# Keeping 32 of 49 blocks of x1 in SBUF from the pass of means to the last pass

### Which function is being tuned?

```python
def layer_1(x, src, dst, Wq, Wk, Wv, gamma, beta):      # x here is x1, the first layer's result
    h = jnp.maximum(_layernorm(x, axis=-1), 0.0)
    Q, K, V = ((h @ W).reshape(N, 8, 64) for W in (Wq, Wk, Wv))
    score = jnp.exp(jnp.clip(jnp.einsum('ehd,ehd->eh', K[src], Q[dst]) / 8, -5.0, 5.0))[..., None]
    wV = jax.ops.segment_sum(V[src] * score, dst, num_segments=N)
    Z = jax.ops.segment_sum(score, dst, num_segments=N)
    a = h + (wV / (Z + 1e-06)).reshape(N, 512)
    mean = jnp.mean(a, axis=0)
    var = jnp.mean(jnp.square(a - mean), axis=0)
    return x + (a - mean) * jax.lax.rsqrt(var + 1e-05) * gamma + beta
```

### Which lines change?

During `attended`, SP issues a load of block w of x1 into a new SBUF tile of 32 blocks right behind the load of block w of h1, for the first 32 blocks; these loads wait for nothing of their own. In `finish`, POOL shifts these 32 blocks in place in the new tile, and DVE adds them from there. The other 17 blocks go through the four buffers as before, except that the first four of them are loaded at the start of the pass without a wait. Arithmetic, and the number of bytes moved in all, stay the same. The declarations and the passing of the two new names are left out below.

```diff
+    KEPT_FOURS = 8
+    KEPT = KEPT_FOURS * NB
...
         def batch_norm(tag, before, gamma, beta, after):
...
+                x1_kept = sb(ctx, "x1_kept", [P, KEPT * D])
+                x1_in = sem("x1_kept_in")
...
         def attended(S1, S2, x1_kept, x1_in):
...
                             sp.dma_start(h1[:, b, :], h1_d[ds(w * P, P), :]).then_inc(h_in[b], 16)
 
-                        with sp.Fori(0, FOURS) as i:
+                        def fetch(w):
+                            sp.dma_start(x1_kept[:, ds(w * D, D)], x1_d[ds(w * P, P), :]).then_inc(x1_in, 16)
+
+                        with sp.Fori(0, KEPT_FOURS) as i:
+                            for b in range(NB):
+                                load(NB * i + b, b)
+                                fetch(NB * i + b)
+                        with sp.Fori(KEPT_FOURS, FOURS) as i:
                             for b in range(NB):
                                 load(NB * i + b, b)
                         load(WINDOWS - 1, 0)
...
                         share_of(S1, ps_1)
 
 
-        def finish(A_bc, C_bc):
+        def finish(A_bc, C_bc, x1_kept, x1_in):
             with ExitStack() as ctx:
                 x1 = sb(ctx, "x1b", [P, NB, D])
                 o = sb(ctx, "o", [P, NB, D])
...
                     @block.sync
                     def _(sp):
                         def load(w, b):
-                            sp.wait_ge(done, w + 1)
                             sp.dma_start(x1[:, b, :], x1_d[ds(w * P, P), :]).then_inc(x_in[b], 16)
 
-                        with sp.Fori(0, FOURS) as i:
+                        for b in range(NB):
+                            load(KEPT + b, b)
+                        with sp.Fori(KEPT_FOURS + 1, FOURS) as i:
                             for b in range(NB):
+                                sp.wait_ge(done, NB * i + b + 1)
                                 load(NB * i + b, b)
+                        sp.wait_ge(done, WINDOWS)
                         load(WINDOWS - 1, 0)
 
                     @block.scalar
...
 
                     @block.gpsimd
                     def _(pool):
+                        def shift_kept(w):
+                            kept = x1_kept[:, ds(w * D, D)]
+                            nc.gpsimd.tensor_tensor(kept, kept, C_bc[:, :], ALU.add).then_inc(shifted, 1)
+
                         def shift(w, i, b):
                             pool.wait_ge(x_in[b], 16 * (i + 1))
                             nc.gpsimd.tensor_tensor(x1[:, b, :], x1[:, b, :], C_bc[:, :], ALU.add).then_inc(shifted, 1)
 
-                        with pool.Fori(0, FOURS) as i:
+                        pool.wait_ge(x1_in, 16 * KEPT)
+                        with pool.Fori(0, KEPT_FOURS) as i:
                             for b in range(NB):
-                                shift(NB * i + b, i, b)
-                        shift(WINDOWS - 1, FOURS, 0)
+                                shift_kept(NB * i + b)
+                        with pool.Fori(0, FOURS - KEPT_FOURS) as i:
+                            for b in range(NB):
+                                shift(KEPT + NB * i + b, i, b)
+                        shift(WINDOWS - 1, FOURS - KEPT_FOURS, 0)
 
                     @block.vector
                     def _(dve):
...
                             dve.wait_ge(done, w + 1)
                             nc.vector.tensor_tensor(ps_a[b][:, :], window(w), A_ps[:, :], ALU.mult).then_inc(scaled, 1)
 
-                        def add(w, i, b):
+                        def add(w, i, b, given):
                             dve.wait_ge(shifted, w + 1)
                             dve.wait_ge(scaled, w + 1)
                             if not isinstance(i, int) or i:
                                 dve.wait_ge(stored[b], 16 * i)
-                            nc.vector.tensor_tensor(o[:, b, :], ps_a[b][:, :], x1[:, b, :], ALU.add).then_inc(done, 1)
+                            nc.vector.tensor_tensor(o[:, b, :], ps_a[b][:, :], given, ALU.add).then_inc(done, 1)
 
                         scale(0, 0)
                         for w in range(NB):
                             scale(w + 1, (w + 1) % NB)
-                            add(w, 0, w)
-                        with dve.Fori(1, FOURS) as i:
+                            add(w, 0, w, x1_kept[:, w * D:(w + 1) * D])
+                        with dve.Fori(1, KEPT_FOURS) as i:
                             for b in range(NB):
                                 scale(NB * i + b + 1, (b + 1) % NB)
-                                add(NB * i + b, i, b)
-                        add(WINDOWS - 1, FOURS, 0)
+                                add(NB * i + b, i, b, x1_kept[:, ds((NB * i + b) * D, D)])
+                        with dve.Fori(KEPT_FOURS, FOURS) as i:
+                            for b in range(NB):
+                                scale(NB * i + b + 1, (b + 1) % NB)
+                                add(NB * i + b, i, b, x1[:, b, :])
+                        add(WINDOWS - 1, FOURS, 0, x1[:, 0, :])
 
         with early, ExitStack() as layer:
             prepare()
```

More of the change, by code:

```diff
@@ L948, in batch_norm @@
                     S2 = sb(inner, "S2" + tag, [P, D])
-                    before(S1, S2)
+                    before(S1, S2, x1_kept, x1_in)
                     coefficients(tag, gamma, beta, S1, S2, A_bc, C_bc)
-                after(A_bc, C_bc)
+                after(A_bc, C_bc, x1_kept, x1_in)
         def coefficients(tag, gamma, beta, S1, S2, A_bc, C_bc, unscale=None):
@@ L1216, in _, with attended @@
                         times(pe, at, -2, 2)
-        def attended(S1, S2):
+        def attended(S1, S2, x1_kept, x1_in):
             with ExitStack() as ctx:
```

### What did one profiled run look like?

How to read it: one execution, slowest core, us unless ns; L and a number is a source line. 1 busy time by engine, 2 the same in 40 slices (tenths; PEclk the granted TensorE clock), 3 DMA queues, 4 the chain that set the end, 5 groups by cost and what they waited for, 6 DMA issues and landing times. The chain is left out here.

```text
span 3545.7 us, 59651 instructions
## 1 busy us (share of the span) xinstructions
PE 2925.5 (83%) x11648; PEld 1495.4 (42%) x11649; DVE 2381.9 (67%) x4592; ACT 1625.2 (46%) x6212; POOL 1870.1 (53%) x1929
## 2 busy tenths in 40 slices
PE   4987777767777774999999999999999999999860
PEld 2442222222222221788874444444444444444410
DVE  4643333333333334555548999999999999999976
ACT  2530000000000001222228999999999999999830
POOL 1017777777777772111116555555555555555376
PEclk9997777787777776999999999999999999999985
DMA  2447777777777773344439898898988888898648
GB/s 88 146 143 207 207 207 207 207 208 207 208 208 208 207 207 120 135 149 149 148 132 334 311 312 307 311 314 309 310 310 309 310 307 311 311 310 309 232 139 284
DMA packets 263475, 828.03 MB, mean 234 GB/s; under 512 B 35237, under 2 KB 35239, under 8 KB 263402
## 3 DMA queue, kind: packets, MB, share of 16 engines
q0 software_dynamic: 197504, 693.22, 60.3%
q1 hardware_dynamic: 58910, 121.60, 10.2%
q10 hardware_dynamic: 7020, 12.80, 0.9%
HBM read 750.45 MB, written 77.83 MB: 234 GB/s over the span
## 5 line engine op out<-in xcount | busy, mean ns | idle before, releaser
L1064 POOL DMA_INDIRECT kv<-kv_d,src_t x880 | 827.7, 941 | 677.3 <-PE psw L1204 509.9
L822 POOL DMA_INDIRECT rows<-y_d,src_t x880 | 844.5, 960 | 485.1 <-issue 246.4
L1085 ACT ACTIVATE kv<-kv,wgt 128x64 f32<-128x64 f32 x4400 | 1096.9, 334 | 0.0
L1201 PE MATMUL psa<-kv,hot 128*128 128x512 f32 x1760 | 863.6, 613 | 29.1 <-ACT kv L1085 27.9
L909 PE MATMUL pss<-rows,hot 128*128 128x512 f16 x1760 | 564.0, 452 | 270.8 <-DMA rows<-y_d,src_t 248.2
L1110 DVE TENSOR_TENSOR kv<-kv,ps_q 128x1024 f32<-128x1024 f32 x440 | 533.0, 1211 | 35.5 <-PE ps_q L1185 20.0
L1123 DVE TENSOR_REDUCE score<-kv 128x16 f32<-128x1024 f32 x440 | 531.2, 1207 | 0.0
L1007 ACT ACTIVATE var<-var 128x512 f32<-128x512 f32 x2 | 1.3, 629 | 1136.6 <-DVE var L994 1136.6
L1201 PEld LDWEIGHTS psa<-kv,hot 128*128 128x128 f32 x1760 | 303.9, 190 | 395.6 <-issue 386.2
L1185 PE MATMUL ps_q<-sums,hotT 128*128 x1760 | 453.9, 381 | 0.0
L843 DVE TENSOR_SCALAR rd<-psc 128x1 f32 (+1 forms) x49 | 7.7, 158 | 545.7 <-PE psc L911 545.7
(11 more groups left out here) (186 smaller groups left out, 3401.7 us busy)
## 6 DMA issues: line engine op xcount, KB each, us to landing
kv_d<-o_sb SPq DMA_DIRECT2D x49, 512.0 KB, 2.8
rows<-y_d,src_t POOLq DMA_INDIRECT x880, 3.7
kv<-kv_d,src_t POOLq DMA_INDIRECT x880, 5.3
y_d<-y SPq DMA_DIRECT2D x49, 256.0 KB, 2.0
x_d<-x_sb SPq DMA_DIRECT2D x49, 256.0 KB, 3.3
h_d<-h SPq DMA_DIRECT2D x49, 256.0 KB, 3.4
h1b<-h_d SPq DMA_DIRECT2D x49, 256.0 KB, 2.9
x1b<-x_d SPq DMA_DIRECT2D x49, 256.0 KB, 4.4
```

The lines of the kernel that those rows point to most:

```text
L822: pool.indirect_dma_start(rows[:, u, g, :], None, y_d[0:N, :], bass.IndirectOffsetOnAxis(src_t[:, m:m + 1], 0)).then_inc(rows_in[u], 16)
L1064: pool.indirect_dma_start(kv[:, u, g, :], None, kv_d[0:N, :], bass.IndirectOffsetOnAxis(src_t[:, m:m + 1], 0)).then_inc(rows_in[u], 16)
L1085: last = nc.scalar.mul(v, v, wgt[:, u, g * HEADS + h:g * HEADS + h + 1])
L1201: nc.tensor.matmul(pss[:, ds(par, D)], hot[:, u, g, :].bitcast(F32), kv[:, u, g, D:2 * D], start=False, stop=(g == G - 1), skip_group_chec ...
```

### What were the times without the change?

| | before |
|---|---|
| time, median of 3 runs | 3550.23 us |
| span of the profiled execution | 3545.7 us |
| busy, PE / DVE / ACT / POOL | 83% / 67% / 46% / 53% |
| HBM traffic over the span | 234 GB/s |
| h1 loads in `attended`, issue to landing | 2.9 us |
| x1 loads in `finish`, issue to landing | 4.4 us |

### What happened to the run time?

Change in run time: -0.54%.

| | before | after |
|---|---|---|
| time, median | 3549.66 us (4 runs, 3548.57 to 3550.3) | 3531.28 us (4 runs, 3529.46 to 3531.72) |
| span of the profiled execution | 3545.7 us | 3529.7 us |
| first load of h1 to first load of x1b issued | 90.8 us (3363.5 to 3454.3) | 90.6 us (3364.1 to 3454.7) |
| first load of x1b issued to last add's start | 83.8 us (3454.3 to 3538.1) | 67.3 us (3454.7 to 3522.0) |

The ratio is 0.9946, 95% interval 0.9932 to 0.9961: the change wins 18.4 us, 14 to 24 by the interval. I had forecast 8 to 9. The two traces differ by 16.0 us, and by stage it is plain where: the last pass is 16.5 us shorter, and the pass before it is not longer at all.

What follows compares the result with a forecast made beforehand. Transfers were taken to bound the last pass, with POOL setting the pace once 36 blocks were at hand. About 13 us gained there, less 5 in the pass before, gave 3541.5 us, range 3534 to 3550.

Steps and rivals of the forecast that it cites:

- -13 + 5: Whole kernel: about 13 us gained in the last pass, about 5 us paid back in the pass before; net 8 to 9.
- The last pass is bound by transfers: Last pass: transfers set the pace, shifts every 1.64 us though one takes 1.26, DMA 0.95 busy at 309 GB/s.
- The price in the pass of means, 5 us: Pass of means: extra reads cost 7 us at most, less what the pass already waits at its start, about 5.
- the false limit, 1.65 us for 512 KB: Pass of means: each of the first 32 blocks takes 1.65 us with the second 256 KB, as in the last pass.
- POOL's sums of squares hide these reads: Pass of means: DVE falls some 15 us behind, but POOL ends the pass, at 1.43 us a block, hiding most.
- The gain in the last pass, 13 to 14 us: Last pass: about 84 us should become 70, removing about 14 us, or 12 if dynamic addresses slow POOL.
- the pace of a block at hand: Last pass: 36 blocks, 32 kept and four loaded at once, go at 1.32 us each, 48 us.
- POOL the pace-maker: Last pass: with 36 blocks at hand, POOL sets the pace, 1.32 us a block.
- The last 13 blocks: End of the last pass: 13 blocks at 1.64 us each, 21 us.
- The rival, TensorE's clock falling in the pass of means: TensorE idles between slower blocks, clock falls to 0.5, pass ends some 30 us late, about 3567 us; slower given 0.10.

### Why was the prediction wrong?

The direction was right and the size was not: 8 to 9 us were forecast, 18.4 measured, and the time lies below the range. The main cause of the measured gain is that the last pass (`finish`) no longer waits, for its first 36 blocks, on a round trip through four buffers. In the trace that pass is 16.5 us shorter (83.8 to 67.3 us), and the pass of means before it (`attended`), which took over the reads of 32 blocks, is not longer (90.8 and 90.6 us). So the traces differ by 16.0 us where -13 + 5 was forecast: 5 us were a price that was not paid, 3 us a gain put too low.

- **"The last pass is bound by transfers": this step failed.** The trace before shows the DMA engines 0.95 busy at 309 GB/s and a block every 1.64 us, and I took that as the most they can move. With 12 buffers for x1 instead of four, and with nothing kept and the same bytes, the same pass ran at 384 to 387 GB/s and the kernel was 11.5 us faster; with eight buffers 10.3. So the bound was the round trip: a load of 4.6 us, a shift of 1.3, an add of 0.7, divided by four buffers, 1.65 us. All three stood in the chain of waits, which I read as a wait for bandwidth; the chain alone does not tell the two apart. In a full transfer, more buffers would have made each load longer and left the pace alone; here the median load took 4.4 us with four buffers and 4.4 with 12, and the pace went from 1.64 to 1.40 us.
- **The price in the pass of means, 5 us, was 0: the same error carried on.** I gave that pass the false limit, 1.65 us for 512 KB. It moved 385 GB/s, 1.36 us. With the 32 blocks read there but not used, and the last pass left as it was, the time did not change: a ratio of 0.9998 (0.9989 to 1.0007).
- **That POOL's sums of squares hide these reads was right, and they hide all of it.** They take 1.48 us a block (71.3 us for 48 steps), more than DVE's 1.36 beside the reads. I had 1.43, which is their distance inside the loop's four blocks; from one round of the loop to the next it is 1.67. With the sums cut to half their columns in both kernels, the gain of the change fell from 19.3 to 12.4 us on one chip: 5.7 us of delay in the trace, no longer covered.
- **The gain in the last pass, 13 to 14 us, was 16.5: a mis-sized term.** That it came so near is because the pace before, 1.64 us, was measured and holds whatever its cause. I took the pace of a block at hand (in SBUF before POOL needs it) from the only two shifts that followed each other in the chain, 1.32 us; it was 1.22, about 3.5 us over 36 blocks. And I called POOL the pace-maker: with half of each kept shift left out the kept blocks still went at 1.20 us, so it is DVE, with POOL barely behind. The last 13 blocks took 23.0 us, 1.77 each, where 21 were forecast; they still wait on four buffers. With their loads put into slots of the new tile whose block was done, the kernel was another 3.8 us faster.
- **The rival, TensorE's clock falling in the pass of means, did not happen.** TensorE was 16.5 to 17.1 of 20 us busy there at a granted clock of 0.95 to 1.00, the higher of its two levels (2.4 GHz) nearly throughout (18.7 us and 1.00 before), and the sums of squares ended the pass in both kernels.

How much of the gain needs the kept blocks? With 12 buffers for x1 and nothing kept the last pass took 71.5 us (3454.1 to 3525.6), at 1.40 us a block and 384 to 387 GB/s. Keeping 32 blocks brings 67.3, though it still ends with four buffers, and with the last loads in such freed slots 61.8. So 11.5 of the 18.4 us are to be had by deeper buffering alone. The rest came here with bytes moved out of the last pass. Whether more buffers for its stores would have brought it too is not shown: they stayed at four in every run, and with 12 load buffers DVE waited 7.5 us for stores.

### What carries over to other kernels?

A busy share of the DMA engines near 1 and a wait for a load in every step of the chain do not prove that bandwidth is the limit: divide the round trip of one buffer (load, use, release) by the number of buffers. If that is the pace, the buffers may be the limit; since a full transfer, whose loads take longer, gives the same quotient, add buffers and see which of the two changes, the pace or the length of a load, before moving bytes. Do not carry a rate from such a pass to another as its ceiling. And before pricing extra work in a pass, find the engine that ends it: here DVE went from 1.18 to 1.36 us a block, and that was free because POOL needed 1.48 us anyway.

### What did the hardware show that I had not expected?

- Transfers of 256 KB between HBM and SBUF reached 383 to 387 GB/s on this one core, as two streams of loads and as loads mixed with stores alike; the DMA share then reads 1.04 to 1.05, against 0.95 at 309 to 319. So a share of 0.95 left room for about a fifth more. With 12 load buffers, the 12 us from 3463 to 3475 even ran at 404 GB/s. The Trainium skill, "DMA: Bandwidth & Descriptors", section "Specifications", gives about 358 GB/s as the HBM limit per core and 435 as the ceiling of the fabric; its section "Bandwidth" says that about 358 is what each core gets when both cores of an HBM domain stream, and that its higher single-core figures were taken with the other core idle. The runs here, on one core, agree with that: 385 lies between the two.
- Four load buffers beside four store buffers did not fill the engines: 309 to 321 GB/s, where 12 load buffers gave 384 to 387. How long a transfer takes depends on what runs beside it. A load of h1 landed 2.9 us after its issue before the change and 4.5 us beside the reads of x1; a store took 2.1 us in the median of the change, where few loads ran, and 4.7 before. The Trainium skill, "SBUF — State Buffer", section "The DMA setup-cost knee", gives each transfer about 2 us that do not shrink with its size, and a fit by which 256 KB take 2.6 us (an estimate from that page). The 2.9 us of the h1 loads agree in size; the stores at 2.1 are shorter.
- POOL's add of 128x512 float32 is recorded as 1.27 us, but 17 to 18 of them start in 20 us, 1.22 us apart in the change's kept blocks; DVE's operations are recorded as 0.68 us and start 0.60 us apart. The busy time of a group can so exceed what it costs, and a pace is better read from first and last starts. When each add waits for the one before it, as the sum of squares does, the pace is 1.48 us; two sums in turn made it 1.23 (59.1 us for 48 steps).
